# Second attention, projected V: VectorE instead of ScalarE copies it out of PSUM

### What is the reference?

```python
# per sequence: s = 512, D = 512, H = 16, HD = 128
q = (h @ wq + bq).reshape(b, s, H, HD).transpose(0, 2, 1, 3)
k = (h @ wk + bk).reshape(b, s, H, HD).transpose(0, 2, 1, 3)
v = (h @ wv + bv).reshape(b, s, H, HD).transpose(0, 2, 1, 3)
q = q * cos + rotate_half(q) * sin
k = k * cos + rotate_half(k) * sin
scores = where(causal, einsum('bhqd,bhkd->bhqk', q, k) / sqrt(HD), min)
probs = softmax(scores)
out = einsum('bhqk,bhkd->bhqd', probs, v) ... @ wo + bo

# state-space scan, one of 16 states n, per channel e, over time t
state = state * exp(delta[t] * A) + (delta[t] * u[t]) * B[t]
y[t] += state * C[t]
```

### What was edited?

The 64 copies of projected V (128x512 f32 in PSUM to bf16 in SBUF) are issued by VectorE in place of ScalarE. On VectorE the first tile's copy of a step stands between the rotation of q and that of k, the second tile's copy behind the row maxima of the scores and ahead of the scan. The releases of bank 6 are counted in `v_free` (VectorE, V tiles) and `w_free` (ScalarE, turns); TensorE waits on the one that belongs to the last user of the bank. The order of TensorE's work, and that of everything else on each engine, stays.

```diff
--- before.py
+++ after.py
@@ -141,6 +141,13 @@
     _t = [("turn", _s - 2, _i) for _i in range(len(TURNS))] if 2 <= _s < H2 + 2 else []
     for _u in _v + _t:
         W_AT[_u] = len(W_AT)
+
+
+def freed(n):
+
+
+    kind = list(W_AT)[n][0]
+    return ("v_free" if kind == "v" else "w_free"), sum(u[0] == kind for u in list(W_AT)[:n + 1])
 
 
 def row_units():
@@ -210,7 +217,7 @@
 q_part q_rest q_parts m_parts ones pv1 on_hi on_lo z_silu gated cx_hi cx_lo pad_zero conv_done
 u_done sp_log delta_done du_done da_done bx_done prod_done y_acc rope_in rope_f rope_hi
 rope_lo nmax2 exp2 sum_inv p_norm o_hi o_lo router_in router_exp comb hm_hi hm_lo x_added dve_own
-act_own m_full g_free gelu y_free w_full w_free x2_out x2_in
+act_own m_full g_free gelu y_free w_full w_free v_free x2_out x2_in
 """.split()
 
 
@@ -667,7 +674,8 @@
                     def bank_w():
 
                         if W.n:
-                            pe.wait_ge(s_["w_free"], W.n)
+                            sem, n = freed(W.n - 1)
+                            pe.wait_ge(s_[sem], n)
                         return PS[:, 6]
 
                     def bank_m():
@@ -775,9 +783,9 @@
                         if h:
                             pe.wait_ge(s_["o_lo"], h)
                         g, hh = h // G2, h % G2
-                        pe.wait_ge(s_["w_free"], W_AT["v", g, T - 1] + 1)
+                        pe.wait_ge(s_["v_free"], T * (g + 1))
                         for i, kts in enumerate(TURNS):
-                            pe.wait_ge(s_["w_free"], W_AT["turn", h, i] + 1)
+                            pe.wait_ge(s_["w_free"], len(TURNS) * h + i + 1)
                             for kt in kts:
                                 at = PT_AT[kt]
                                 last = nc.tensor.matmul(PS[:, 7, P * kt:S], vp[:, g % 2, kt, P * hh:P * (hh + 1)],
@@ -902,7 +910,8 @@
                                 turn(s - 2, 2)
                             for w in range(2 - len(wos), 2 if ahead else 0):
                                 project_qk(s + 1, w)
-                        pe.wait_ge(s_["w_free"], len(W_AT))
+                        pe.wait_ge(s_["v_free"], H2)
+                        pe.wait_ge(s_["w_free"], len(TURNS) * H2)
                         if joined:
                             to_features(ROWS_X)
                         project_out_last(H2 // G2 - 1)
@@ -1179,11 +1188,6 @@
                         for k in states_in(step):
                             load_b(k)
                             load_c(k)
-
-                    def values_in(s, t):
-
-                        act.wait_ge(s_["w_full"], W_AT["v", s // G2, t] + 1)
-                        nc.scalar.activation(vp[:, s // G2 % 2, t], PS[:, 6], ACT.Copy).then_inc(s_["w_free"], 1)
 
                     def turn_out(h, i):
 
@@ -1281,14 +1285,10 @@
                             if 2 <= s < H2 + 2:
                                 normalised(s - 2)
                             vs = v_units(s)
-                            if vs:
-                                values_in(s, vs[0])
                             decays(s)
                             c_copy(s, True)
                             for k in states_in(s + 1):
                                 load_c(k)
-                            if len(vs) > 1:
-                                values_in(s, vs[1])
                             if 2 <= s < H2 + 2:
                                 turn_out(s - 2, 0)
                             c_copy(s, False)
@@ -1730,6 +1730,11 @@
                                                        op_at(h // G2)[:, 0, h % G2], ALU.add,
                                                        ALU.subtract).then_inc(s_["o_lo"], 1)
 
+                    def v_in(s, t):
+
+                        dve.wait_ge(s_["w_full"], W_AT["v", s // G2, t] + 1)
+                        nc.vector.tensor_copy(vp[:, s // G2 % 2, t], PS[:, 6]).then_inc(s_["v_free"], 1)
+
                     def row_maxima(h):
                         for u in range(2):
                             dve.wait_ge(s_["b_full"], 2 * h + u + 1)
@@ -1847,10 +1852,15 @@
                         for s in range(STEPS):
                             units = list(scans[s])
                             wos = wo_units(s) if s < STEPS - 1 else []
+                            vs = v_units(s)
                             for w in range(2 if s < H2 else 0):
                                 rope_in(s, w)
+                                if vs and w == 0:
+                                    v_in(s, vs[0])
                             if 1 <= s <= H2:
                                 row_maxima(s - 1)
+                            if len(vs) > 1:
+                                v_in(s, vs[1])
                             if units:
                                 scan(units.pop(0))
                             if wos:
```

### Where does the old version spend its time?

One profiled execution on the slowest core, in us unless ns is written; L12 is line 12 of the kernel. 1 busy time (PEld: TensorE's weight loads), 2 busy tenths in 40 slices (PEclk: granted clock), 3 DMA queues, 4 the chain that ended last, 5 costly groups with the idle time before them and its releaser, 6 DMA issues. The chain is left out here.

```text
span 2853.9 us, 27894 instructions
## 1 busy us (share of the span) xinstructions
PE 2199.6 (77%) x9642; PEld 985.4 (35%) x9808; DVE 1909.1 (67%) x2564; ACT 1281.5 (45%) x2183; POOL 1274.7 (45%) x616
## 2 busy tenths in 40 slices
PE   2326566689978887689978887589978887699989
PEld 1101112344543223244543222244444222355544
DVE  5698865898874645798884654698894672545431
ACT  5234464355542554454542455355453354244432
POOL 2698882796642011596653011396572111111111
PEclk6656767899988999799988999799988898899989
DMA  4454553322214112232214102222215002122111
GB/s 191 120 151 163 159 192 104 112 69 86 89 51 81 42 38 60 75 107 80 83 58 98 42 11 72 86 92 81 83 63 113 30 13 74 48 74 74 60 56 59
DMA packets 72315, 238.44 MB, mean 84 GB/s; under 512 B 10400, under 2 KB 26272, under 8 KB 52464
## 3 DMA queue, kind: packets, MB, share of 16 engines
q1 hardware_dynamic: 46832, 152.76, 17.7%
q10 hardware_dynamic: 25344, 83.90, 8.9%
HBM read 190.35 MB, written 41.68 MB: 81 GB/s over the span
## 5 line engine op out<-in xcount | busy, mean ns | idle before, releaser
L1986 DVE TENSOR_REDUCE nm<-PS 128x1 f32<-128x512 f32 x512 | 333.5, 681 | 183.5 <-PE PS L964 180.7
L1488 POOL TENSOR_TENSOR ys<-ys,region 128x1024 f32<-128x1024 f32 x128 | 360.7, 2818 | 135.9 <-DVE region L1700 135.9
L1499 POOL TENSOR_TENSOR region<-region 128x1024 f32<-128x1024 f32 x128 | 358.8, 2804 | 54.6 <-DMA region<-xd_d 26.6
L1406 ACT ACTIVATE region<-PS 128x1024 f32<-128x1024 f32 x256 | 257.9, 1022 | 248.6 <-PE PS L975 221.9
L408 PE MATMUL PS<-ht,pair 128*128 128x512 bf16 x755 | 298.3, 395 | 66.4 <-PEq L424 58.5
L1696 DVE TENSOR_TENSOR_SCAN region<-region 128x1024 f32<-128x1024 f32 x96 | 330.1, 3438 | 13.7 <-ACT region L1164 10.9
L407 PE MATMUL PS<-ht,pair 128*128 128x512 bf16 x728 | 287.4, 395 | 63.1 <-ACT region L1212 23.4
L964 PE MATMUL PS<-region 96*128 96x512 bf16 x512 | 222.9, 441 | 144.6 <-DVE nm L1986 130.0
L1539 POOL TENSOR_TENSOR region<-region 128x512 f32<-128x512 f32 x128 | 202.7, 1593 | 248.7 <-DVE region L1722 244.9
L409 PE MATMUL PS<-ht,pair 128*128 128x512 bf16 x749 | 295.0, 394 | 0.7
L975 PE MATMUL PS<-region 99*128 99x512 bf16 x512 | 209.9, 431 | 55.5 <-ACT region L1406 48.1
(11 more groups left out here) (219 smaller groups left out, 4191.2 us busy)
## 6 DMA issues: line engine op xcount, KB each, us to landing
pair<-pair_d SPq DMA_DIRECT2D x96, 1024.0 KB, 5.1
region<-xd_d ACTq DMA_DIRECT2D x128, 256.0 KB, 3.5
pair<-chunks ACTq DMA_DIRECT2D x24, 1024.0 KB, 7.0
pair_d<-pair ACTq DMA_DIRECT2D x24, 1024.0 KB, 4.8
region<-stk_d SPq DMA_DIRECT2D x120, 128.0 KB, 5.0
stk_d<-region SPq DMA_DIRECT2D x20, 384.0 KB, 2.9
xt<-x SPq DMA_DIRECT2D x4, 1024.0 KB, 6.3
region<-region SPq DMA_DIRECT2D x32, 128.0 KB, 7.3
```

What stands on the lines that cost most here:

```text
L1406: nc.scalar.activation(pt1[:, n % 2, q - 1:q + 1], src, ACT.Exp, scale=SCALE1).then_inc(*Bf.one())
L1488: nc.gpsimd.tensor_tensor(y, y, mem.bx[:, i % 2], ALU.add).then_inc(s_["y_acc"], 1)
L1499: nc.gpsimd.tensor_tensor(mem.bx[:, i % 2], mem.du[:, NE * u:NE * (u + 1)], mem.bb[:, s % 2].unsqueeze(1).to_broadcast([P, NE, S]), ALU.mu ...
L1986: nc.vector.tensor_reduce(nm1[:, c % 2, i:i + 1], src, AX.X, ALU.max, negate=True).then_inc(*Af.one())
```

### What were the times without the change?

| | before |
|---|---|
| median of 3 runs | 2856.39 us (2855.53 to 2860.47) |
| the profiled execution | 2855.72 us, span 2853.9 us, mean granted clock 0.867 |
| TensorE matmul busy | 2199.6 us (77%) |
| VectorE busy | 1909.1 us (67%) |
| ScalarE busy | 1281.5 us (45%) |
| GpSimd busy | 1274.7 us (45%) |

### What did the forecast say?

First scanning steps were taken as bound by VectorE and GpSimd together, later ones mostly by TensorE. Costs of 1.5 to 6 us in all and a small ScalarE gain netted plus 2.5 us: 2859.0 us, range 2848 to 2870.

### Did it help?

New time over old: 1.0091, so slower.

| | before | after |
|---|---|---|
| median | 2855.96 us (2853.14 to 2860.47, 4 runs) | 2882.44 us (2881.19 to 2883.88, 4 runs) |
| ratio, 95% interval | | 1.0091 (1.0074 to 1.0109) |
| span of the profiled execution | 2853.9 us | 2880.4 us |
| its mean granted clock | 0.867 | 0.861 |

The kernel became 26.5 us slower. The forecast was 2859.0 us in 2848 to 2870.

A forecast was written before the change was run, and what follows sets the result against it.

The forecast's parts named there:

- VectorE's hidden slack: First steps of scanning loops: the scan lasts 4.16 us against 2.28 us elsewhere, 1.9 us of it waiting inside the instruction.
- The first steps put at nothing: First steps of scanning loops: one or two copies (0.7 or 1.4 us) fit in the 1.9 us before the scan proceeds.
- Steps 10 and 14: Later steps of scanning loops: copies fill VectorE further, TensorE gets banks late; part of 0.5 to 2 us a loop.
- The offset that the prediction counted on: Steps 10 and 14: VectorE's 1.40 us wait for ScalarE partly offsets the added copies.
- K's rotation behind V: Copy between the rotations: k's rotation waits for the V projection; counted within 0.5 to 2 us a loop.
- The fourth loop: Fourth loop: VectorE has idle time for the copies; no separate cost given.
- The gain of ScalarE: ScalarE, relieved of 0.60 us per tile: small gain, as TensorE waited for its V copy only once, 0.9 us.
- The prediction's way to the faster side: ScalarE hands over probabilities and exponentials earlier, 2.5 us a loop, about 2847 us; chance of over 0.2% faster 0.19.

### Why was the prediction wrong?

**The measured outcome.** With all V copies on VectorE the kernel took 2882.44 us against 2855.96 us, 26.5 us more. The main cause is the hand-over of PSUM bank 6 in step 6 of each loop with a scan beside it, where two V tiles pass through the bank in one step. VectorE lags TensorE there; TensorE idled 3.54 us until VectorE reached the first copy, and in the first loop it then ran the 12 projection matmuls at a granted clock of 0.50. That put the turn of the probabilities off from 4.1 to 10.8 us into the step, ScalarE and with it VectorE waited behind it, and the step took 21.12 instead of 16.06 us. Putting back the two copies of step 6 alone (8 copies of 64 in the kernel) gave 2863.09 us, so these eight carry 19.4 us; in the fourth loop, which has no scan, step 6 took 16.81 us before and after.

**VectorE's hidden slack: right.** The prediction said that in the first steps the scan starts while GpSimd's operation is under way and spends 1.9 us waiting inside, so that one or two copies cost nothing. With 1.42 us of extra copies per two-tile step that touched neither V nor bank 6, the scan fell from 4.16 to 2.70 us and steps 0 to 15 of the loops grew by 0.2 us together. The Trainium skill, "GPSIMD Engine Reference", section "1. Specifications", says that GpSimd shares its SBUF interfaces with VectorE and contends with VectorE instructions that have two SBUF inputs. This case agrees: the scan, with two such inputs, takes 2.28 us alone and 4.16 us when it starts just behind a GpSimd operation.

**The first steps put at nothing: the step that failed.** For the first steps of a loop, step 6 among them, the prediction asked only whether the copies' work fits in VectorE's slack (0.68 us each; they measured 0.69), found that it does, and put the cost there at nothing. It asked who waits for the copies' end for the later steps alone. Of ScalarE's copies it saw that TensorE had waited for one only once, 0.9 us, and took the hand-over for a small matter. In fact step 6 lost 5.1, 2.5 and 2.5 us in the three loops. The wait of 0.9 us was short because ScalarE came in time: it made the first copy of step 6 while TensorE was still at the scores, and had stood waiting 0.40 us for the second. What the change moved was a release, from an engine that was ahead to one that was behind. The slack of 1.9 us lies in a scan that started 6.3 us into VectorE's step (621.87 against 615.58 us), while the release is needed at the start of the step; the slack helped VectorE's total and did nothing for TensorE.

**The clock: not in the sum.** The prediction had no term for what TensorE does after an idle stretch. In step 6 of the first loop the projection's 12 matmuls followed each other at 0.43 us instead of 0.22 us, 2.3 us more from the first to the last start, on top of the wait of 3.54 us. In the second and third loops it was 1.6 us more behind the same wait, since the first three matmuls still followed each other at about 0.22 us, and the step grew by 2.5 us instead of 5.1. The Trainium skill, "TensorE: Matmul & The Clock Gate", Part 1, says that the gate passes either half or all of the clock pulses and that idling brings the half; the granted clock of 0.50 over the projection and 1.00 soon behind it agree.

**Steps 10 and 14: about as forecast, and a small part of the loss.** The prediction put its 0.5 to 2 us a loop into the later steps, where VectorE, filled further by the copies of steps 10 and 14, would give TensorE its banks back late. From the scores in step 8 to those in step 11, and from step 12 to step 15, TensorE took within 0.1 us what it took before. But in step 11 of each scanning loop it now waited 1.26 us for q's rotation (1.25 to 1.26 us in step 15 too), for which it had not waited there before. The row of TensorE after, in step 11 of the first loop:

```profile
708.52 0.38 PE L414 MATMUL PS<-pair,region 128*128 128x512 bf16 x1 [1.26 <-DVE region L1722]
```

From the scores in step 11 to those in step 12 it took 25.7, 26.0 and 26.0 us, against 24.7, 23.0 and 24.7 us. From the scores in step 8 to those in step 16 that leaves 0.8, 2.7 and 1.0 us more, 4.5 us in all and inside the 1.5 to 6 us of the forecast; in the second loop some 1.7 us of it is TensorE's clock, as that stretch ran at a granted clock of 1.00 before and of 0.93 after. The offset that the prediction counted on did not come: VectorE's waits for ScalarE in step 10 of the first loop grew from 0.33 and 1.40 us to 1.12 and 1.39 us.

**K's rotation behind V: real, but not at this place.** The prediction said that the copy between the rotations makes k's rotation wait for the V projection. VectorE did wait, up to 2.9 us in the steps with one V tile of the first loop. With only those steps on VectorE the kernel took 2852.96 us, 0.9986 of before (0.9972 to 1.0000), so that cost nothing that can be measured. With all copies on VectorE and the first of each step moved ahead of q's rotation as well, VectorE waited 8.40 us in step 8, TensorE then waited for its banks, and the kernel took 2910.46 us.

**The fourth loop: right.** VectorE has idle time without a scan; the loop's steps 0 to 15 grew by 0.7 us.

**The gain of ScalarE: right that it is small.** The best split found here, with the 32 copies of the one-tile steps moved, took 2852.96 us, 4.0 us under the 2856.99 us of the kernel before beside it, at the edge of what the runs resolve. The prediction's way to the faster side, 2.5 us a loop from waits that end earlier, gives its 2847 us only if it is counted for about four loops; for the three with a scan it gives 2849 us.

**What stays open.** Step 6 by its own length accounts for 10.0 us (5.1, 2.5 and 2.5), yet putting it back returned 19.4 us. Of the difference, 7.0 us show outside the loops, where the instructions are the same and the granted clock was 0.84 to 0.85 with the change and 0.85 to 0.86 without step 6's copies; no run ties that to one wait. One execution of each kernel was profiled, and these same stretches took 1876.2 us before and 1869.4 to 1880.3 us in the other kernels that left the first copy behind q's rotation, so a few microseconds there are no finding. The part that is seen at its place is the 10.0 us. With the first copy of each two-tile step back on ScalarE the kernel took 2874.49 us, though step 6 then lost only 4.7 us in the three loops. The extra copies that hung on nothing took the kernel to 2862.46 us, 5.5 us over before, and that too shows outside the loops. Putting the other two-tile steps back as well gave another 10 us, of which 3.6 us show in the loops. And with only the copies of the steps with two V tiles on VectorE the kernel took 2870.86 us, 13.9 us over before and not 26.5 us.

### What carries over to other kernels?

A copy out of PSUM is two things, work and the release of a bank. When it moves to another engine, put the time at which that engine reaches it beside the time at which TensorE needs the bank, step by step, above all where one bank is used twice in a step; idle or hidden slack later in the step does not help. An engine that is idle before a copy, waiting for it, is not wasted: it is what makes the release prompt. If such work is to be moved, move only the steps in which the new engine is ahead of TensorE, or in which TensorE's wait holds up nothing that sets the pace: in step 5 of the first loop TensorE waited 1.42 us for VectorE's only V copy of the step, and the step kept its 16.05 us. And price a new idle stretch of TensorE with the slow matmuls behind it.

### What did the runs show of the hardware?

- A scan of 128x1024 f32 with two SBUF inputs took 2.28 us alone and 4.16 us behind a GpSimd operation that was under way; put off by 1.42 us, it took 2.70 us and ended nearly when it would have. A long instruction can hold slack that no idle time shows.
- After 3.54 us without work TensorE's granted clock was 0.50 over the next 12 matmuls in the first loop (0.61 to 0.63 us each instead of 0.38), and in step 6 of the other two loops, behind a wait of the same length, the first three of the 12 took 0.38 to 0.39 us and the other nine 0.50 to 0.63 us: the price of the same wait differs from one place to the next.
- VectorE copied 128x512 f32 out of PSUM in 0.69 us where ScalarE took 0.60 us.
